# Joined attention: maxima over two score blocks at once, four score banks, and transposed queries in the bank of the projections

**Profile.** How to read it: one execution, slowest core, us unless ns; L and a number is a source line. 1 busy time by engine, 2 the same in 40 slices (tenths; PEclk the granted TensorE clock), 3 DMA queues, 4 the chain that set the end, 5 groups by cost and what they waited for, 6 DMA issues and landing times.

```text
span 2091.7 us, 40789 instructions
## 1 busy us (share of the span) xinstructions
PE 1970.5 (94%) x15712; PEld 1513.8 (72%) x15712; DVE 1285.9 (61%) x3127; ACT 784.9 (38%) x1382; POOL 333.9 (16%) x617
## 2 busy tenths in 40 slices
PE   5889989889999996879999999999999999999998
PEld 3444444356777774558888888888888888888887
DVE  4777877736777765975555555555555555555554
ACT  2666666634555542432222222222222222222222
POOL 4545555211222211430000000000000000000000
PEclk9999999987999975559999999999999999999999
DMA  5554555110011001100000000000000000000002
GB/s 170 150 150 136 157 166 155 29 39 22 22 33 32 23 12 61 36 31 16 16 1 16 16 16 1 16 16 16 3 14 16 16 16 1 16 16 1 1 11 71
DMA packets 67951, 90.74 MB, mean 43 GB/s; under 512 B 10288, under 2 KB 44208, under 8 KB 67504
## 3 DMA queue, kind: packets, MB, share of 16 engines
q1 hardware_dynamic: 46256, 50.25, 8.2%
q10 hardware_dynamic: 21504, 37.88, 5.7%
HBM read 73.00 MB, written 14.73 MB: 42 GB/s over the span
## 4 chain that ended last, share of the span: by engine, by line
PE 55%; issue 0%; DVE 0%; DVEq 0%
PE y_ps L1635 19%; PE gate_ps L1620 18%; PE up_ps L1620 18%; DVE q_all L1702 0%; DVEq L1593 0%
## 5 line engine op out<-in xcount | busy, mean ns | idle before, releaser
L1660 ACT ACTIVATE silu<-gate_ps 128x512 f32<-128x512 f32 x272 | 162.4, 597 | 845.2 <-PE gate_ps L1620 845.2
L1686 DVE TENSOR_TENSOR h<-up_ps,silu 128x512 f32<-128x512 f32 x272 | 188.0, 691 | 453.5 <-PE up_ps L1620 453.5
L1635 PE MATMUL y_ps<-w_hi,h_hi 128*128 128x256 f32 x1088 | 307.6, 283 | 1.6 <-issue 1.6
L1635 PE MATMUL y_ps<-w_lo,h_hi 128*128 128x256 f32 x1088 | 307.4, 283 | 0.0
L1635 PE MATMUL y_ps<-w_hi,h_lo 128*128 128x256 f32 x1088 | 307.4, 282 | 0.0
L1702 DVE SCALAR_TENSOR_TENSOR q_all<-y_ps,comb_all,q_all 128x256 f32<-128x256 f32 x544 | 237.8, 478 | 73.1 <-PE y_ps L1635 72.2
L490 DVE TENSOR_REDUCE top<-s_ps 128x1 f32<-128x257 f32 x512 | 196.7, 414 | 80.9 <-PE s_ps L240 80.2
L1635 PEld LDWEIGHTS y_ps<-w_hi,h_hi 128*128 128x128 f32 x1088 | 207.7, 191 | 7.7 <-issue 1.8
L1635 PEld LDWEIGHTS y_ps<-w_lo,h_hi 128*128 128x128 f32 x1088 | 207.4, 191 | 6.7
L1635 PEld LDWEIGHTS y_ps<-w_hi,h_lo 128*128 128x128 f32 x1088 | 208.1, 191 | 0.0
L359 ACT ACTIVATE probs<-t_ps 128x512 f32<-128x512 f32 x256 | 153.7, 604 | 86.9 <-PE t_ps L249 80.8
(11 more groups left out here) (216 smaller groups left out, 3129.4 us busy)
## 6 DMA issues: line engine op xcount, KB each, us to landing
ctx_sb<-in_ctx_t ACTq DMA_DIRECT2D x32, 1028.0 KB, 7.0
raw<-in_experts SPq DMA_DIRECT2D x17, 768.0 KB, 4.2
parts_scratch<-kv_parts SPq DMA_DIRECT2D x96, 64.5 KB
k_stack<-parts_scratch SPq DMA_DIRECT2D x64, 96.8 KB
x_sb<-in_x ACTq DMA_DIRECT2D x32, 128.0 KB, 2.9
x_c<-in_x SPq DMA_DIRECT2D x16, 256.0 KB, 2.9
x_scratch<-x_b SPq DMA_DIRECT2D x16, 256.0 KB, 2.2
x_f<-x_scratch SPq DMA_DIRECT2D x16, 256.0 KB, 2.7
```

What stands on the lines that cost most here:

```text
L1635: mm = nc.tensor.matmul(y_ps[j % 2][:, c, :], hp[:, 2 * (j % 2) + half, P * c:P * (c + 1)], wp[:, e % 2, 2, half, :], start=(i == 0), stop ...
L1660: nc.scalar.activation(silu[:, u % 2], gate_ps[u % 2][:], ACT.Silu).then_inc(s["silu_out"], 1)
L1686: nc.vector.tensor_tensor(h[:, u % 2], up_ps[u % 2][:], silu[:, u % 2], ALU.mult).then_inc(s["h_out"], 1)
```

**Old kernel.**

| what | value |
|---|---|
| time, median of 3 | 2084.21 us (2081.43 to 2087.96) |
| the profiled execution | 2093.53 us, its span 2091.7 us |
| PE busy over the span | 1970.5 us (94%) |
| DVE busy | 1285.9 us (61%) |
| ACT busy | 784.9 us (38%) |
| L490, one maximum of 128 x 257 from PSUM | 512 times, mean 414 ns |
| L240, one score matmul of 257 columns | 512 times |
| L359, one exponential of 128 x 512 | 256 times, mean 604 ns |
| L515, VectorE transpose of 128 x 512 from PSUM | 0.70 us at 309.23 us |
| waits of VectorE's maxima for scores (L490 <- L240) | 80.2 us in all |

**Task.**

```python
def _L0_xattn_ref(q, kv, mem, w_q, w_kv, w_concat):
    c = jnp.concatenate([mem, kv], axis=1)          # mem and kv are both the context
    qh = (q @ w_q).reshape(B, L, N_HEAD, D_HEAD).transpose(0, 2, 1, 3)
    kvp = c @ w_kv
    k, v = (kvp[..., :D_HEAD], kvp[..., D_HEAD:])
    attn_score = jnp.einsum('bhid,bjd->bhij', qh, k) / np.sqrt(D_HEAD)
    attn_prob = jax.nn.softmax(attn_score, axis=-1)
    out = jnp.einsum('bhij,bjd->bhid', attn_prob, v)
    out = out.transpose(0, 2, 1, 3).reshape(B, L, D)
    return out @ w_concat
...
x = x + _L0_xattn_ref(_layernorm(x, axis=-1), ctx_1024, ctx_1024, ...)
x = x + _L0_attn_ref(...)      # self-attention with a feed-forward part
x = x + _L0_ffn_ref(...)       # 16 experts and a shared one
```

**Patch.** Four score banks instead of three. Two blocks' maxima are taken by one operation over two banks, eight operations a group in place of 16. The bank `m_ps` is gone: the transposed queries and the turned maxima are written to `in_ps`, and waits are added so that each user of the bank follows the copy of the one before it. VectorE's copy of the turned maxima (`rows_out`) moves ahead of the first maxima of batch 2, and the other small operations of VectorE stand around the paired maxima.

```diff
-        CTX, XR, KR, VR, QR, SB = 3, 3, 5, 6, 4, 3
+        CTX, XR, KR, VR, QR, SB = 3, 3, 5, 6, 4, 4
...
-        m_ps = pb("m_ps", [P, 1024], BF16)
         in_ps = pb("in_ps", [P, 512])
+        m_ps = in_ps[:].bitcast(BF16)
         top_ps = m_ps[:, 0:P]
...
                 def queries(g):
                     pe.wait_ge(s["xnt_out"], g + 1)
+                    if g:
+                        pe.wait_ge(s["stack_out"], 2 * g - 1)
...
                 def project(g):
                     pe.wait_ge(ctx_in[g % CTX], 16 * (g // CTX + 1))
                     pe.wait_ge(s["q_out"], g + 1)
+                    if g >= 3:
+                        pe.wait_ge(s["top_row_out"], g - 2)
...
                 def turn_values(g):
                     pe.wait_ge(s["kv_out"], g + 1)
                     pe.wait_ge(s["last_spread"], g + 1)
+                    if g:
+                        pe.wait_ge(s["stack_out"], 2 * g)
...
                 def turn_queries(g, r):
                     pe.wait_ge(s["wide_out"], 2 * (g + 1))
-                    if g or r:
-                        pe.wait_ge(s["stack_out"], 2 * g + r)
-                    if r == 1 and g >= 2:
-                        pe.wait_ge(s["top_row_out"], g - 1)
+                    if r == 0:
+                        pe.wait_ge(s["xnt_out"], min(g + 2, G))
+                        pe.wait_ge(s["val_out"], g + 1)
+                    else:
+                        pe.wait_ge(s["kv_out"], min(g + 2, G))
+                        pe.wait_ge(s["stack_out"], 2 * g + 1)
+                        if g >= 2:
+                            pe.wait_ge(s["top_row_out"], g - 1)
...
                 def turn_top(g):
                     pe.wait_ge(s["top_lo"], g + 1)
                     pe.wait_ge(s["stack_out"], min(2 * (g + 2) + 1, 2 * G))
+                    pe.wait_ge(s["q_out"], min(g + 4, G))
+                    pe.wait_ge(s["val_out"], min(g + 3, G))
+                    if g:
+                        pe.wait_ge(s["top_row_out"], g)
...
                 def scores(g, b, blk):
-                    if n >= SB:
-                        pe.wait_ge(s["top_out"], n - SB + 1)
+                    if blk % 2 == 0 and n >= SB:
+                        pe.wait_ge(s["top_out"], n // 2 - 1)
...
-                def maximum(g, b, blk):
-                    n = 16 * g + 4 * b + blk
-                    dve.wait_ge(s["s_sum"], n + 1)
-                    if g and b == 0 and blk == 0:
+                def maxima(g, b, half):
+                    n = 16 * g + 4 * b + 2 * half
+                    dve.wait_ge(s["s_sum"], n + 2)
+                    if g and b == 0 and half == 0:
                         dve.wait_ge(s["top_rest"], g)
-                    nc.vector.tensor_reduce(top[:, b, blk:blk + 1], s_ps[:, n % SB, 0:KEYS], AX, ALU.max).then_inc(s["top_out"], 1)
+                    nc.vector.tensor_reduce(top[:, b, 2 * half:2 * half + 2], s_ps[:, n % SB:n % SB + 2, 0:KEYS], AX, ALU.max).then_inc(s["top_out"], 1)
...
                     for b in range(GB):
-                        if in_range(i - 2):
-                            maximum(i - 2, b, 0)
                         if b == 0 and in_range(i - 6):
                             turn_heads(i - 6)
+                        if b == 2 and in_range(i - 3):
+                            rows_out(i - 3)
                         if b == 3 and in_range(i):
                             spread_last(i)
                         if in_range(i - 2):
-                            maximum(i - 2, b, 1)
+                            maxima(i - 2, b, 0)
                         if b == 0 and in_range(i - 6):
                             divide(i - 6)
-                        if b == 2 and in_range(i - 3):
-                            rows_out(i - 3)
                         if b == 1 and in_range(i + 1):
                             stats_of(i + 1)
                         if in_range(i - 2):
-                            maximum(i - 2, b, 2)
+                            maxima(i - 2, b, 1)
                         if b == 3 and in_range(i + 1):
                             normalise(i + 1)
-                        if in_range(i - 2):
-                            maximum(i - 2, b, 3)
```

More of the change, by code:

```diff
@@ L351, in stack @@
                     nc.scalar.copy(q_stack[:, g % QR, :, 8 * r:8 * r + 8, :].rearrange("p b h t -> p h b t"),
-                                   m_ps[:].rearrange("p (h b t) -> p h b t", h=8, b=GB)).then_inc(s["stack_out"], 1)
+                                   m_ps.rearrange("p (h b t) -> p h b t", h=8, b=GB)).then_inc(s["stack_out"], 1)
                 def exps(g, b, c):
@@ L483, in values_out @@
                     nc.vector.tensor_copy(v_ring[:, g % VR, :, :, 0:XD], v_new[:, :, :, XD:]).then_inc(s["val_out"], 1)
-                def maximum(g, b, blk):
-                    n = 16 * g + 4 * b + blk
-                    dve.wait_ge(s["s_sum"], n + 1)
-                    if g and b == 0 and blk == 0:
+                def maxima(g, b, half):
+                    n = 16 * g + 4 * b + 2 * half
+                    dve.wait_ge(s["s_sum"], n + 2)
+                    if g and b == 0 and half == 0:
                         dve.wait_ge(s["top_rest"], g)
-                    nc.vector.tensor_reduce(top[:, b, blk:blk + 1], s_ps[:, n % SB, 0:KEYS], AX, ALU.max).then_inc(s["top_out"], 1)
+                    nc.vector.tensor_reduce(top[:, b, 2 * half:2 * half + 2], s_ps[:, n % SB:n % SB + 2, 0:KEYS], AX, ALU.max).then_inc(s["top_out"], 1)
                 def split_top(g):
-                    dve.wait_ge(s["top_out"], 16 * (g + 1))
+                    dve.wait_ge(s["top_out"], 8 * (g + 1))
                     if g:
```

**Outcome.** Change in run time: +2.2%.

| | before | after |
|---|---|---|
| time, median of 4 runs | 2082.82 us (2080.14 to 2087.96) | 2130.95 us (2122.92 to 2136.77) |
| ratio after / before | | 1.0225, 95% interval 1.0186 to 1.0265 |
| the profiled execution, its span | 2093.53, 2091.7 us | 2129.86, 2128.1 us |
| last group's final product of the attention (DVE `q_all`) starts at | 429.5 us | 472.1 us |
| an ordinary group of the attention takes | 11.74 us | 13.31 us |

The change made the kernel 48.1 us slower. The attention ends 42.6 us later in the traces. What follows it takes 2091.7 - 429.5 = 1662.2 us before and 1656.0 us after, and it lies between 1653 and 1665 us in all the traces of this study, so it has no part in the loss, and it varies by itself from run to run.

What follows compares the result with a forecast made beforehand. TensorE was taken to set the pace in the joined attention. New waits of 2.7 us a group, less 0.5 and 0.5, gave 1.7 us over about 29 full groups, 49 us: 2133 us, range 2102 to 2165.

Steps and rivals of the forecast that it cites:

- the sum behind the forecast: Joined attention: 2.7 us of new waits a group, less 0.5 and 0.5, is 1.7 us; over about 29 full groups, 49 us.
- VectorE's saving: Maxima on VectorE: eight paired ones save about 1.0 us a group, hardly any on the path, as VectorE idles over 2 us.
- xn_t, before the first query transposes: Shared bank: the first query transposes must wait until the copy of xn_t ends, about 0.5 us a group.
- q_stack, before the queries: Shared bank: the queries' matmuls, 0.89 us after the transposes, now wait for q_stack's copy, ending at 1.81 us: 0.9 us.
- q, before the turned maxima: Shared bank: the wait for the copy of q costs about 0.4 us a group.
- the rows of maxima, before the projection: Shared bank: the projection waits for a paired maximum and the rows' copy, about 1.2 us in place of 0.54: 0.7 us.
- kv, before the second transposes: Shared bank: the wait for the copy of kv costs about 0.2 us a group.
- credited: old waits that go: TensorE, per group: 0.5 us off for the removed wait, 0.5 for late DMAs and DVE waits that now hide.
- late DMAs and DVE waits: Joined attention: delays from late loads and from VectorE that already cost 0.5 us a group and would now hide.
- The other side: Copies finish behind other TensorE work, paired maxima take back VectorE's backlog: 0.4 us a group gained, 2072 us; faster: chance 0.08.

**Why the prediction was right.**

**The outcome and its cause.** The forecast was 2133 us (2102 to 2165), slower with a chance of 0.87; measured were 2130.95 us, ratio 1.0225. The loss comes from the shared bank: with the bank shared, but single maxima in three banks, the kernel took 2115.68 us (ratio 1.0158); with the paired maxima, but the bank not shared, 2094.72 us (1.0060). (The latter's maxima leave out the last of the 257 keys to free a bank; left out in the changed kernel too, that gave 2132.08 us, no change.) The ordinary group of the kernel with the bank not shared is shorter than before the change; the kernel is slower all the same because five groups, held up by loads that came late, took 30 us more than ordinary ones. The ordinary group goes from 11.74 to 13.04 us by the sharing alone, to 11.34 us by the pairing alone, and to 13.31 us by both; in all three VectorE's copy of the rows of maxima is moved ahead. That the forecast of 49 us lost lies within 1 us of the measured 48.1 is luck: the interval of the ratio reaches from 39 to 55 us, and the sum behind the forecast, 1.7 us times 29 groups, is not quite the one that the traces show (below).

**What bounds the attention.** The prediction said TensorE, and that VectorE's saving would hardly count. So it was: VectorE's idle time ahead of the maxima grew from 80.9 to 139.5 us, and with the bank shared in both, the group with paired maxima is 0.27 us longer than the one with single maxima (13.31 against 13.04 us), since the copy of the rows of maxima stands behind a longer maximum. The size was off: the forecast had 1.0 us a group saved on VectorE, from 8 x 0.13 us, and measured were 0.66 us (196.7 against 175.5 us over 32 groups). Back to back, single maxima already overlap (two in 0.76 us), so the mean of one, times two, overstates what they cost.

**The new waits.** TensorE runs in order and in each group the bank is filled seven times (turned input, query transposes, queries, turned maxima, projection, query transposes, turned values), so each refill has to follow ScalarE's or VectorE's copy of the fill before; in an ordinary group five of the seven are held up by it. Forecast and measured, term by term, in us a group, from the starts of TensorE's steps:

| wait for the copy of | forecast | measured |
|---|---|---|
| xn_t, before the first query transposes | 0.5 | 0.48 |
| q_stack, before the queries | 0.9 | 0.31, or 0.90 with the old wait that lay there |
| q, before the turned maxima | 0.4 | 0.43 |
| the rows of maxima, before the projection | 0.7 | 0.74 |
| kv, before the second transposes | 0.2 | 0.16 |
| credited: old waits that go | -1.0 | -1.16 (0.57 and 0.59) |
| together | 1.7 | 1.55, of 1.57 between the periods |

The old waits are that of the second query transposes for the copied rows of maxima (0.57; the prediction's 0.5) and that for a score bank (0.59). The 0.16 is 0.57 less the 0.41 us by which the step to the second transposes became shorter. With the turned maxima given a bank of their own the period was 12.20 us against 13.30, and with the transposed queries given one 12.26 us, near what these terms say; with both out of the shared bank it was 11.34 us.

**The step that was half right.** The prediction took 1.0 us off the new waits for what goes or now hides; half of that, 0.5 us, it put to "late DMAs and DVE waits". In an ordinary group of before there is no late DMA: the 0.59 us is TensorE waiting for a score bank, until VectorE has taken the group's second maximum, which stands behind its splitting of the last group's maxima and a transpose. The forecast read its distances from a group in which TensorE had just stood 0.93 us for a late load (until 309.35 us), and in which this wait did not show. The late DMAs were something else: a few longer groups, some 9 us in all, which the slower loop does not have. The prediction did not tell them apart.

**From the group to the total.** 1.7 us over 29 groups gave 49 us; the traces have 42.6 us more of attention: 7.8 us in the first five groups, where the bank alone makes a chain (12.3 us for a group without scores, 9.5 before), and the rest from 26 groups at 1.57 us less about 6 us of long groups that disappear. The difference to the 48.1 us of the medians is within the scatter of the runs (2122.92 to 2136.77 us after).

**The other side** (2072 us, from paired maxima that take back VectorE's backlog and gain 0.4 us a group) did not come about. Without the shared bank the group is 0.40 us shorter, but that the size agrees is luck: TensorE's wait for the copied rows of maxima, 0.57 us, goes, and 0.17 us comes back elsewhere, and the wait for a score bank stays. The copy of the rows was moved ahead in every kernel with paired maxima, and it can explain the 0.57 us by itself; the move was not tried apart from the pairing. Even with the shorter group the kernel was slower than before (ratio 1.0060), and about level with it (0.9966) once the rows of maxima were loaded ahead of the next weights.

As the Trainium skill has it (PSUM — Partial Sum Buffer, section "PSUM bank collisions raise a hardware error"), two engines must not be on one bank and the same quadrant of 32 partitions at the same time, whichever addresses they touch, and a kernel guards a bank with semaphores. No run here shows an unguarded access. In the trace of the kernel after, each of the five refills in the table begins only when the copy before it has ended. Together they wait 2.7 us a group by the forecast and as much by measurement (0.48 + 0.90 + 0.43 + 0.74 + 0.16), of which the 0.90 counts the old wait that it covers.

**What to carry to other kernels.**

A PSUM bank is a place in a schedule, not only room: before two users are put into one bank, add up, for each refill, the copy that it must wait for less the other work that stands between in the order of the engine that fills it. A wider operation on an engine that is already waiting brings nothing if the bank for it is taken from the engine that sets the pace. When a loop gets faster, look at the order in which its small urgent loads and its large ones are issued.

**What the runs showed of the hardware.**

In the kernel with paired maxima and no shared bank, a small load (12 KB, the rows of maxima) whose issue came behind that of a 1,028 KB load of another queue was not there for 5.7 us in the group looked at, and the five groups where this happened took 16.3 to 18.5 us instead of 11.34; issued ahead of it, it mostly came in time. In the kernel after, where it is always 2.5 us or more ahead and 5.5 us or more ahead of its use, it came in time every time. It also came late behind a large load of its own queue: with a 1,024 KB load of weights issued 0.5 us before it, and the 1,028 KB one only 1.9 and 2.5 us after it, TensorE started 6.6 and 7.6 us after its issue, having waited for it (the kernel with the turned maxima in a bank of their own). The Trainium skill says (DMA: Bandwidth & Descriptors, section "Rules for kernel authors") that loads from different issuing engines run on the same 16 DMA engines and interleave. The traces agree in so far as the small load came late behind a large one of either queue; no run here puts the 12 KB and the 1,028 KB load on one queue.

The stall costs more than its wait. After TensorE had stood still for 3.4 us, the granted clock was 0.50 (the level of 1.2 GHz) for the next 5.8 us, and 1.00 (2.4 GHz) after that; it had begun to fall while TensorE still stood (0.78 over the last 2.4 us). The windows in the kernel with the paired maxima and no shared bank:

```profile
238.30:240.70 2.40, 0.00 (x0) 0.00 (x0) 0.43 (x1) 0.00 (x0) 0.00 (x0) 0.78 0.55 195
240.70:246.50 5.80, 5.73 (x24) 4.19 (x25) 2.15 (x5) 3.35 (x6) 0.00 (x0) 0.50 0.41 95
246.60:253.00 6.40, 6.25 (x62) 2.76 (x65) 4.03 (x10) 4.14 (x7) 5.80 (x12) 1.00 0.21 52
```

There the query transposes took 1.06 us in place of 0.61. The group took 16.9 us, 5.5 more than 11.34, for a wait of 3.4 us. The many short waits of the kernel after, up to 0.7 us each between 110 and 380 us, left the clock at 1.00.
